# Two transformer layers on one core: ordered weight loads, a tanh gate, query parts moved by DMA, low parts on GpSimd

**Profiler page.** One profiled execution on the slowest core, in us unless ns is written; L12 is line 12 of the kernel. 1 busy time (PEld: TensorE's weight loads), 2 busy tenths in 40 slices (PEclk: granted clock), 3 DMA queues, 4 the chain that ended last, 5 costly groups with the idle time before them and its releaser, 6 DMA issues.

```text
span 1468.9 us, 19049 instructions
## 1 busy us (share of the span) xinstructions
PE 1311.4 (89%) x6337; PEld 563.3 (38%) x6337; DVE 1088.7 (74%) x2289; ACT 845.8 (58%) x1621; POOL 110.8 (8%) x227
## 2 busy tenths in 40 slices
PE   4688889889999965899999999999999999999884
PEld 3354445344443432433333333333433333333322
DVE  3677696688645668778888788888879888987324
ACT  2445535554555421177777666777666776777660
POOL 2010010001010100000000002000110000000033
PEclk9669899899999975689999999999999999999897
DMA  3000000000000000000000000000000000000000
GB/s 100 1 1 1 1 1 1 0 1 1 1 1 1 0 1 0 1 1 1 2 1 1 1 1 9 1 1 1 1 1 8 1 1 2 1 1 1 1 8 8
DMA packets 9010, 6.13 MB, mean 4 GB/s; under 512 B 2184, under 2 KB 8272, under 8 KB 8912
## 3 DMA queue, kind: packets, MB, share of 16 engines
q1 hardware_dynamic: 8912, 4.91, 1.2%
HBM read 3.66 MB, written 1.05 MB: 3 GB/s over the span
## 4 chain that ended last, share of the span: by engine, by line
PE 71%; DVE 15%; ACT 7%; issue 4%; POOL 1%; DMA 1%; SPq 1%; DVEq 0%; POOLq 0%; ACTq 0%
PE ps L749 24%; PE ps L730 16%; PE ps L650 8%; DVE MP L1161 7%; PE ps L726 6%; ACT PR L926 4%; PE ps L655 4%; PE ps L646 2%; PE ps L712 2%; ACT QO L825 1%; PE ps L661 1%; PE ps L679 1%; DVE ps L1158 1%; PE ps L615 1%; PE ps L690 1%
## 5 line engine op out<-in xcount | busy, mean ns | idle before, releaser
L926 ACT ACTIVATE PR<-ps 128x512 f32<-128x512 f32 (+2 forms) x1344 | 699.1, 585 | 414.1 <-PE ps L730 224.3
L1161 DVE TENSOR_REDUCE MP<-ps 128x1 f32<-128x512 f32 x1216 | 764.2, 682 | 133.9 <-PE ps L650 87.4
L749 PE MATMUL ps<-PR,V 128*32 128x512 f32 (+2 forms) x2688 | 435.6, 605 | 0.7 <-ACT OS L825 0.7
L730 PE MATMUL ps<-Q,KO 64*128 64x512 f32 x1024 | 363.1, 466 | 26.6 <-ACT PR L926 20.6
L650 PE MATMUL ps<-KO,Q 64*128 64x512 f32 x1024 | 354.5, 447 | 16.3 <-DVE MP L1161 12.2
L730 PEld LDWEIGHTS ps<-Q,KO 64*128 64x128 f32 x1024 | 153.6, 186 | 350.3 <-ACT PR L926 290.3
L650 PEld LDWEIGHTS ps<-KO,Q 64*128 64x128 f32 x1024 | 164.4, 191 | 85.0 <-DVE MP L1161 47.9
L726 PE MATMUL ps<-QO,KO 97*128 97x512 f32 (+3 forms) x320 | 144.7, 464 | 21.2 <-ACT PR L926 18.8
L655 PE MATMUL ps<-KO,QO 96*128 96x512 f32 (+2 forms) x320 | 127.9, 441 | 19.5 <-DVE QO L1137 13.7
L749 PEld LDWEIGHTS ps<-PR,V 128*32 128x32 f32 (+1 forms) x2688 | 74.1, 116 | 130.6 <-issue 60.4
L726 PEld LDWEIGHTS ps<-QO,KO 97*128 97x128 f32 x320 | 62.8, 201 | 152.0 <-ACT PR L926 97.0
(11 more groups left out here) (179 smaller groups left out, 748.7 us busy)
## 6 DMA issues: line engine op xcount, KB each, us to landing
Q<-MR SPq DMA_DIRECT2D x64, 2.0 KB
result<-V SPq DMA_DIRECT2D x4, 256.0 KB, 2.3
H<-in_L_attn_wq SPq DMA_DIRECT2D x1, 512.0 KB, 6.7
HQT<-in_L_attn_wo SPq DMA_DIRECT2D x1, 512.0 KB, 5.0
ew<-in_L_ffn_expert_w SPq DMA_DIRECT2D x1, 512.0 KB
bq<-in_L_attn_bq SPq DMA_DIRECT2D x12, 0.1 KB
wd<-in_L_ffn_w_down SPq DMA_DIRECT2D x1, 176.0 KB, 3.7
wg<-in_L_ffn_w_gate SPq DMA_DIRECT2D x1, 128.0 KB, 4.4
```

The costliest lines, as they stand in the source:

```text
L730: m = nc.tensor.matmul(dst[:, :], KO1[rows, g, kt * P:(kt + 1) * P], Q1[rows, it, h // 2, :], start=True, stop=True)
L749: nc.tensor.matmul(dst, VO[layer][:, kt, g, :], PR[:, u % NP_RING, q0:QC], start=kt == 0, stop=kt == key_tiles(layer, c) - 1).then_inc(pv_ ...
L926: nc.scalar.activation(PR[:, u % NP_RING, q0:QC], ps[:, 8 - nb + u % nb, q0:QC], ACT.Exp, scale=SCALE[layer]).then_inc(exp_done, 1)
L1161: v.tensor_reduce(MP[:, buf, h, q, kc:kc + 1], bank[:, 0:w], AX, ALU.max).then_inc(free, 1)
```

**Timings so far.**

| quantity | before |
|---|---|
| time, median of 3 | 1472.44 us (1469.91 to 1474.29) |
| profiled execution, own time | 1470.66 us |
| its span in the profile | 1468.9 us |
| TensorE busy | 1311.4 us, 89% |
| VectorE busy | 1088.7 us, 74% |
| ScalarE busy | 845.8 us, 58% |
| GpSimd busy | 110.8 us, 8% |
| mean granted TensorE clock | 0.929 |
| chain that ended last | TensorE 71%, VectorE 15%, ScalarE 7%, issue 4% |

**Computes.**

```python
x = layernorm(x + attn0(x))    # 8 query heads, 2 key heads through a latent of 32, causal
x = layernorm(x + ffn0(x))     # silu(gate) * up, then down; inputs and weights in blockwise FP4, width 352
x = layernorm(x + attn1(x))    # 16 heads of 8, 4 key groups, biases, not causal
x = layernorm(x + moe1(x))     # softmax gate with threshold 0.1, 8 dense experts

def fp4_quant_dequant(x):      # blocks of 16
    scale = maximum(max(abs(xb)) / 6.0, 1e-12)
    ...
def ffn0(x):
    h = silu(fp4_linear(x, w_gate)) * fp4_linear(x, w_up)
    return fp4_linear(h, w_down)
```

**Patch.**

1. The loads are issued in order of use (query weights and up-projections, key weights, tokens, the rest), with a semaphore per group; those of layer 1 are issued by GpSimd's queue. The query weights are folded ahead of the first transposes of the tokens. The big memsets move from GpSimd to VectorE.
2. The gate's silu becomes `(tanh(g/2) + 1) * g`, half of which is silu; the half is put into the sum after the down-projection, and the lower bound of the scale is doubled.
3. For all query groups of layer 0 but those of the first chunk, ScalarE copies the high part once, VectorE writes one low part, and twelve DMAs put them into the rows of the operand.
4. For queries and keys of layer 1, ScalarE writes the whole and the scaled part in two passes, and GpSimd subtracts; VectorE has no part in it.

```diff
         @block.sync
+            sp.dma_start(wq, A["L0_attn_wq"]).then_inc(ld["query"], 16)
+            sp.dma_start(wup[:, 0, :], A["L0_attn_wk_up"]).then_inc(ld["query"], 16)
+            sp.dma_start(wup[:, 1, :], A["L0_attn_wv_up"]).then_inc(ld["query"], 16)
+            sp.dma_start(wkd[:, :], A["L0_attn_wk_down"]).then_inc(ld["keys"], 16)
+            sp.dma_start(X[:, :, :], ...).then_inc(ld["x"], 16)
             sp.dma_start(qa[:, 0:P], A["consts"][:, CONST_W:]).then_inc(ld["masks"], 16)
-            sp.dma_start(X[:, :, :], ...).then_inc(ld["x"], 16)
-            for dst, src in ((wq, ...), (wkd, ...), (wvd, ...), (wup ...), (wup ...), (wo, ...)):
-                sp.dma_start(dst, src).then_inc(ld["attn0"], 16)
+            sp.dma_start(wvd[:, :], A["L0_attn_wv_down"]).then_inc(ld["attn0"], 16)
+            sp.dma_start(wo, ...).then_inc(ld["attn0"], 16)
...
+                    if by_dma(step):
+                        sp.wait_ge(heads_copied, heads)
+                        for part, row in ((HIGH, 0), (HIGH, LAT), (LOW, 2 * LAT)):
+                            if row == 2 * LAT:
+                                sp.wait_ge(side_free[k % NS], n.side // NS + k // NS + 2)
+                            for h in range(HG):
+                                sp.dma_start(QO[row:row + LAT, step[3], h, :].bitcast(f32),
+                                             part[h * LAT:(h + 1) * LAT, :].bitcast(f32)).then_inc(q_moved, 16)
...
-            yield from before[:1] + fold + before[1:5] + interleave(ffn_weights[:opening], before[5:])
+            yield from fold[:4] + before[:2] + fold[4:] + before[2:5] + interleave(ffn_weights[:opening], before[5:])
...
+        def by_dma(item):
+            return item[0] == "q0" and item[2] > 0
...
                     if step == ("wqT", 0):
-                        pe.wait_ge(ld["attn0"], 16 * 6)
+                        pe.wait_ge(ld["query"], 16 * 3)
                         pe.wait_ge(consts_set, 1)
+                    if step == ("xT", 0):
+                        pe.wait_ge(ld["x"], 16)
+                    if step == ("k0", 0, 0):
                         pe.wait_ge(weights_ready, 1)
+                    if kind == "fold_o" or step == ("v0", 0):
+                        pe.wait_ge(ld["attn0"], 16 * 2)
...
         @block.scalar
+                    if by_dma(item):
+                        if moved_at[0]:
+                            act.wait_ge(q_moved, MOVES * moved_at[0])
+                        moved_at[0] += 1
+                        i = copy(HIGH, bank)
...
+                if kind in BY_POOL:
+                    t = tails_at[0]
+                    if t >= len(WHOLE):
+                        act.wait_ge(tailed, t + 1 - len(WHOLE))
+                    dst, bias, low_bias, low = of_parts(item)
+                    nc.scalar.activation(WHOLE[t % len(WHOLE)], bank, ACT.Identity, bias=bias)
+                    i = nc.scalar.activation(dst, bank, ACT.Identity, bias=low_bias, scale=low)
...
+                if kind == "gate":
+                    full()
+                    nc.scalar.activation(H[:, item[1], :], bank[:, 0:FF], ACT.Tanh, scale=0.5).then_inc(gated, 1)
...
-                    elif kind == "silu":
-                        nc.scalar.activation(H[:, :, :], H[:, :, :], ACT.Silu).then_inc(act_out, 1)
...
         @block.gpsimd
-            nc.gpsimd.memset(V0[:, :, :, :], 1.0).then_inc(stored, 16)
-            nc.gpsimd.memset(V1[:, :, :, :], 1.0).then_inc(exp_done, 4)
+                    if kind in BY_POOL:
+                        pool.wait_ge(side_free[k % NS], n.side // NS + k // NS + 2)
+                        dst = of_parts(step)[0]
+                        nc.gpsimd.tensor_tensor(dst, WHOLE[tails % len(WHOLE)], dst.bitcast(f32),
+                                                ALU.subtract).then_inc(tailed, 1)
+                        tails += 1
...
         @block.vector
+                if by_dma(item):
+                    v.tensor_tensor(LOW, bank, HIGH.bitcast(f32), ALU.subtract).then_inc(free, 1)
...
+                elif kind == "gate":
+                    h = H[:, item[1], :]
+                    dve.wait_ge(gated, n.gates + cnt.gates)
+                    v.scalar_tensor_tensor(h, h, 1.0, bank[:, 0:FF], ALU.add, ALU.mult).then_inc(free, 1)
...
-                    link(v.tensor_tensor(R[:, :, :], tiles, chunk_of(item[1]), ALU.add))
+                    part = 1.0 if kind == "y0" else 0.5
+                    link(v.scalar_tensor_tensor(R[:, :, :], tiles, part, chunk_of(item[1]), ALU.mult, ALU.add))
```

More of the change, by code:

```diff
@@ L96, in build @@
         V0 = sb("V0", [P, NT, G0, VW0])
+        HIGH, LOW = Q1[:, 2, 0, :], Q1[:, 2, 1, :]
         V1 = sb("V1", [P, NT, G1, VW1])
@@ L118, in build @@
         WVO = sb("WVO", [P, G0, D])
-        wg = sb("wg", [P, 3, D])
-        wu = sb("wu", [P, 3, D])
+        wgu = sb("wgu", [P, 6, D])
+        wg, wu = wgu[:, 0:3, :], wgu[:, 3:6, :]
         wd = sb("wd", [P, FF])
@@ L133, in build @@
         wq = flat(H[:, :, :])[:, 0:1024]
+        wkd = flat(H[:, :, :])[:, 1024:1024 + G0 * LAT]
         wqT = qc[:, 0:1024].rearrange("p (h d) -> p h d", d=D)
@@ L137, in build @@
         HQT = sb("HQT", [P, QT, 3, P])
-        wo = HQT[:, :, :, :].rearrange("p q j d -> p (q j) d")[:, 0:8, :]
+        spare = HQT[:, :, :, :].rearrange("p q j d -> p (q j) d")
+        wo = spare[:, 0:8, :]
+        wup = spare[0:LAT, 8:10, :]
+        wupT = spare[:, 10, 0:2 * LAT].rearrange("p (j l) -> p j l", l=LAT)
+        WHOLE = (sb("WHOLE", [P, QC])[:, :], flat(wgu[:, 0:QC // D, :]))
         Wq1, Wo1 = sb("Wq1", [P, D]), sb("Wo1", [P, D])
@@ L171, in build @@
         SCORE_BANKS = (2, 3)
-        ld = {n: sem("loaded_" + n) for n in ("x", "attn0", "ffn0", "attn1", "moe", "const", "masks")}
+        ld = {n: sem("loaded_" + n) for n in ("x", "query", "keys", "attn0", "ffn0", "attn1", "moe", "const", "masks")}
         side_full = sem("side_full")
@@ L178, in build @@
         ones_set = sem("ones_set")
+        cleared = sem("cleared")
         heads_copied = sem("heads_copied")
+        gated = sem("gated")
+        tailed = sem("tailed")
         made = sem("made")
@@ L188, in build @@
         q_ready = sem("q_ready")
+        q_moved = sem("q_moved")
         var_ready = sem("var_ready")
@@ L243, in attended0 @@
                     + quantised("quant_x", c, 0) + quantised("quant_x", c, 1)
-                    + gaps("2 3 1 1 1 1 2 1 1 1", [("xq", c)] + [("gate", q) for q in range(QT)] + [("silu",)]
+                    + gaps("2 3 1 1 1 2 1 1 1", [("xq", c)] + [("gate", q) for q in range(QT)]
                            + [("up", q) for q in range(QT)]))
@@ L272, in build @@
         VO = (V0, V1)
+        MOVES = 16 * 3 * HG
+        def by_dma(item):
+            return item[0] == "q0" and item[2] > 0
         def diagonal(layer, c, kt):
@@ L278, in build, with of_parts @@
         MADE = ("row_max", "quant_x", "quant_h", "norm1", "norm2", "gate_w")
-        IN_PARTS = ("q0", "k0", "k1", "q1")
+        IN_PARTS = ("q0", "k0")
+        BY_POOL = ("q1", "k1")
         QUANTS = ("quant_x", "quant_h", "quant_w")
         BY_VECTOR = ("norm0", "quant_w", "stats", "final") + MADE
-        BY_SCALAR = ("silu", "gate_exp")
+        BY_SCALAR = ("gate_exp",)
         BANKLESS = BY_VECTOR + BY_SCALAR + ("out_copy", "sum")
         ON_ACT = ("xT", "wqT", "wupT", "fold_q", "fold_o", "v0", "wgT", "wuT", "wdT", "w1T", "on0", "on1", "xq",
-                  "gate", "hqT", "x2T", "x3T", "gwT", "shift")
+                  "hqT", "x2T", "x3T", "gwT", "shift") + BY_POOL
+        def of_parts(item):
+            g, c = item[1:3]
+            if item[0] == "k1":
+                return (KO1[:, g, c * QC:(c + 1) * QC], bk13[:, g:g + 1], bk_low[:, g:g + 1], low_k)
+            it, pair = item[3:]
+            return (Q1[:, it, pair, :], bq13[:, pair, g:g + 1], bq_low[:, pair, g:g + 1], low_q)
         def key_tiles(layer, c):
@@ L475, in __init__ @@
                 self.heads = sum(k in IN_PARTS for k in kinds)
+                self.tails = sum(k in BY_POOL for k in kinds)
                 self.rstd = sum(k in ("y0", "down", "y1", "stats") for k in kinds)
                 self.acts = sum(k in BY_SCALAR for k in kinds)
+                self.gates = kinds.count("gate")
                 self.logits = kinds.count("logits")
@@ L527, in _ @@
             sp.dma_start(wd[:, :], A["L0_ffn_w_down"]).then_inc(ld["ffn0"], 16)
[L528 to L546, removed]
@@ L547, in _ @@
-            sp.dma_start(eb[:, :], A["L1_ffn_expert_b"]).then_inc(ld["moe"], 16)
             out_v = A["out"].rearrange("b (t p) d -> p (b t) d", p=P)
             def walk(steps, n, lag):
-                k, chunks = 0, 0
+                k, chunks, heads = 0, 0, 0
                 for step in steps:
+                    heads += step[0] in IN_PARTS
+                    if by_dma(step):
[6 more added lines that the diff above has]
```

(70 more changed lines are left out.)

48 lines of the change are left out of this document (13 added, 35 removed).

**After the run.** Faster: a run takes 1.6% less time than it did.

| quantity | after |
|---|---|
| time, median of 4 | 1449.26 us (1447.37 to 1452.92) |
| ratio to the kernel before | 0.9842, 95% interval 0.982 to 0.9863 |
| profiled execution, own time | 1448.44 us |
| its span | 1446.6 us |
| TensorE busy | 1302.3 us, 90% |

What follows compares the result with a forecast made beforehand. TensorE, busy 89% of the span, was taken to bound most of the kernel; the terms 7 + 16 + 5 + 8 - 6 = 30 us off 1472 gave 1442 us, between 1424 and 1459 us.

Steps and rivals of the forecast that it cites:

- Query groups: Layer 0 query groups: one 0.59 us copy replaces ScalarE's pieces and duplicate in six of eight; 16 us, plus 5 us slow matmuls.
- The moves may be late for the first groups: Query groups moved by DMA: the moves may arrive late for the first groups, a reason to count 16 us, not 22.
- Opening: Kernel start: query weights fold while tokens still arrive, without waiting for the output weights; 7 us, all on the path.
- Gate: Feed-forward gate: tanh sharing the exponential's table saves 3.9 us in each of four chunks, half on the path; 8 us.
- Second layer: Query and key projections: ScalarE's second pass of 0.78 us may add 0.2 us for each of 28; 6 us slower.

**Why the prediction was right, and where it was not.**

The prediction was 1442 us (1424 to 1459) and 1449.3 us was measured; the kernel became faster, as forecast, by 22 us instead of 30.

**The main cause.** Of the change, the query groups of layer 0 bring the gain: ScalarE used to write each group in four pieces of 0.59 us and a duplicate of 1.91 us, and meanwhile no exponential could be computed. With the direct writes put back alone, the changed kernel had a ratio to the kernel before of 0.9985 (21 us of the gain gone); with the moves by DMA alone in the kernel before, the ratio was 0.9849 (22 us gained). That it is ScalarE's time, and not VectorE's three saved operations or the use of DMA, was shown by a kernel that kept the moves and put only that ScalarE time back: ratio 1.0015.

**Query groups, 16 us for waits and 5 us for slow matmuls: right in sum, wrong in the split.** The prediction took one stall, with four products in 1.91 us instead of 1.01 us after it, and counted the wait as the large term. The total moved by 21 to 22 us, the sum of both terms, but the shares are about the other way round. The exponentials come in the same order in all the kernels, so they mark the same place of the work; from the first of them to number 256, over the same 1431 matmuls, the moves alone saved 25.1 us: 7.4 us of standing still and 17.6 us in the time of the matmuls. Between the changed kernel and the same with direct writes it was 9.8 and 13.5 us. The prediction had only one batch of products slow after each stall; in fact the granted clock of the kernel before was 0.50 in the whole stretch from 260 to 270 us, in which TensorE was busy for 9.76 us (1.0 stands for 2.4 GHz, half of it for 1.2 GHz). From 45 to 410 us it was 0.90 before and 0.95 after the change. Nor do six groups save 3.7 us each: three bring 18.7 us in all, and the first three, whose moves are partly late, 3 to 5 us. That the sum came out is partly luck, since one term was too high and the other too low.

With only ScalarE's time put back, four products took 1.91 us at 265 us, after one stall, and 1.01 us again at 269 us. The Trainium skill, in "TensorE: Matmul & The Clock Gate", section "HAM oscillation — how this bites in real kernels", describes this of another kernel, where gaps of waiting drop the clock again and again; the rows agree with it, with ScalarE in the place of a DMA.

**The moves may be late for the first groups: right.** TensorE waited 7.7 us once for a move by DMA, since twelve issues of 0.6 us and a landing of 2.03 us follow ScalarE's copy. The later groups lie far enough ahead of their use, and no further wait of that kind is in the trace.

**Opening, 7 us: about right.** The first exponential came 5.7 us earlier; with the old opening put back alone the kernel was 4 us slower (ratio 0.987, interval 0.9836 to 0.9903). The output weights left the chain as said. What stands in their place is VectorE's memsets, which hold ScalarE until 6.84 us.

**Gate, 8 us: this step failed in the total.** The prediction took 3.9 us of ScalarE's time per chunk and put half of it on the path. The table loads fell from nine to one. The Trainium skill says in "ScalarE: Activation LUTs", section "Table sets: the hidden batching unit", that exp and tanh are in one set; the trace agrees, with no load left between them. But with the silu put back alone the kernel took 1449.1 us, ratio 0.9829 (0.98 to 0.9858), against 0.9842, so the term is zero within the measurement, and at most about 3 us. In the profiled executions the tanh is 6.9 us ahead at exponential number 256 and 7.6 us at the first of the second layer, near the forecast, and only 1.8 us at the last. The second layer is the same work in both and took 5.9 us longer in the kernel with the tanh: TensorE stood still for 31.4 and 32.3 us, but its matmuls took 773.3 and 766.6 us, at a granted clock of 0.977 and 0.989. So in these two executions what was saved in the first layer was given back through the clock in the second, a term that the prediction did not have. Why the clock was lower there stays open; over all executions it was 0.927 to 0.936 with the tanh and 0.932 to 0.937 with the silu.

**Second layer, 6 us slower: right in sign, low in size, and not by the mechanism named.** A second pass of ScalarE per query and key projection was priced as a delay of 0.2 us for 28 of them; the kernel has 48 (32 query and 16 key projections). With the low parts on VectorE again the changed kernel took 1440.5 us, ratio 0.9772, so the move to GpSimd costs about 10 us, between 5 and 15. The forecast delay in the second layer is hardly there: from 630 to 1380 us TensorE waits 18.4 us for exponentials with two passes and 18.3 us with one, and from the layer's first exponential to its last it stands still for 31.4 and 30.9 us. Of the loss, 5.6 us are seen at the end of the first layer, where the first projections of the second are made. About 2.6 us of it come in every kernel with two passes and GpSimd, in part as a longer wait for the keys' low parts (3.6 instead of 1.8 us). The other 3.0 us come from a fall of the granted clock, 0.86 over 24 us instead of 1.00, in which the same 18 matmuls took 6.6 us instead of 3.6 us. The kernel with the silu has the same two passes there and kept 1.00, so the second pass alone does not bring that fall. Where the rest of the 10 us lies, and how it divides between the second pass and GpSimd's slower subtraction, no run shows.

Against the forecast the gate is 8 us short, the second layer 4 us and the opening 3 us, 15 us in all, while the total is short by 8 us only.

**What stays open.** The parts do not add up: opening and gate together are worth 2 us when they are undone one by one in the changed kernel, but 11 us by the distance from the kernel with the moves alone (0.9849) to the one with moves, opening and tanh (0.9772). The intervals of these ratios are 0.2 to 0.3% to each side, so a good part of this may be measurement. The traces show one way in which parts can interact: the same stretch of work kept the clock in one kernel and lost it in another, 3.0 us at one place, for a reason that no run shows, and the second layer took between 798.9 and 808.8 us in eight kernels with almost the same time standing still. Whether this or the second pass of ScalarE explains the 9 us was not tested.

**What to carry to other kernels.**

Where one engine serves both a critical stream and side work, price a side item by how long it keeps the stream waiting in one piece, and add all the matmuls that run slow until the clock is back, which here were more than half of the cost; its share of that engine's busy time tells little, as ScalarE was busy only 58% here. Cutting such a train from 4.3 us to 0.6 us in six places was worth 22 us, while removing eight table loads in four places gained about 7 us in the first layer of one trace and nothing that could be measured in the total. Handing work from VectorE to the idle GpSimd cost about 10 us here: it added a pass to ScalarE, which the stream waits for, and the slower engine delivered the keys later.

**What the runs showed of the hardware.**

- One side train of 4.3 us on ScalarE was followed by a fall of TensorE's granted clock to its lower level: four products took 1.91 us instead of 1.01 us. The clock stayed at half from 260 to 270 us, through 22 matmuls. The stretch with six such trains stood at 0.90 instead of 0.95.
- A like wait did not always bring the fall: at the end of the first layer, in the same sequence of work, 18 matmuls took 6.6 us at a granted clock of 0.86 (over 24 us) in one kernel and 3.6 us at 1.00 in another, although TensorE had waited 1.3 us for exponentials around it in the first and 3.3 us in the second.
- Twelve DMAs of 64 KB, from SBUF to SBUF, cost 0.6 us each on the issuing queue, one after the other, and landed 2.0 us after their issue (median of 72): the issue, not the transfer, set the delay of a group.
- GpSimd's subtraction of 128 x 512 float32 took 1.28 us (median), against 0.75 us for VectorE's fused operation in the kernel before. TensorE waited for the key parts that GpSimd makes twice, 3.6 us in all; with VectorE it was once, 1.8 us.
